# Relational graph layer on one core: type weights turned inside SBUF, the table's zeros written in 18 parts, later edge sets loaded behind the first table stores

## The diff under test

The mixed weights are no longer stored to DRAM and loaded back. Sixteen transfers, one for each type, go from SBUF to SBUF: 16 partitions of 1024 values become 128 rows of 128. SyncE issues five of each half and GpSimd three. The zeros, now for the existing nodes only, are written in 18 parts of at most 32 rows: four when the weights have been turned, and one more with each table tile that is copied. The bases are loaded first, ahead of most of the features. The edges of the later sets are issued between the first table stores. Three of the seven groups of transposed features are copied between table tiles instead of ahead of them, and some steps of VectorE and TensorE change places.

```diff
@@ -89,6 +89,11 @@
 PARTIAL = 5
 EARLY = NB - PARTIAL
 
+FILL = 32
+FILLS = -(-(NODES - EARLY * P) // FILL)
+FILLS_FIRST = 4
+assert FILLS - FILLS_FIRST <= EARLY - 2
+
 RG = 28
 RR = 12
 GU = 4
@@ -102,6 +107,8 @@
 ENDS = [[*range(PB, WIDTH[0], PB), WIDTH[0]], [*range(PB, 4 * PB, PB), *range(4 * PB, WIDTH[1], 8), WIDTH[1]]]
 BATCHES = [len(ends) for ends in ENDS]
 FIRST_SELF = 200
+BY_POOL = 3
+TAIL = 48
 
 
 
@@ -125,7 +132,6 @@
             return ctx.enter_context(nc.semaphore(name))
 
         table = nc.dram_tensor("table", (NB * P * TYPES, D), F32).ap()
-        weights = nc.dram_tensor("weights", (TYPES, D, D), F32).ap()
 
         x_sb = sb("x_sb", [P, NB, D], F32)
         xT = sb("xT", [P, 2, NB, P], F32R)
@@ -292,8 +298,8 @@
         mix_ready = sem("mix_ready")
         wmix_made = sem("wmix_made")
         wmix_copied = sem("wmix_copied")
-        w_stored = [sem(f"w_stored{i}") for i in range(2)]
         w_ready = [sem(f"w_ready{i}") for i in range(2)]
+        w_ready_too = [sem(f"w_ready_too{i}") for i in range(2)]
         xT_made = sem("xT_made")
         xT_copied = sem("xT_copied")
         x_low = sem("x_low")
@@ -360,38 +366,46 @@
         SRC_ALL = 16 * SETS
         REST_ALL = 32 * SETS
 
+        def turn_weights(engine, r, s):
+
+            half, a = divmod(r, TYPES // 2)
+            engine.dma_start(W[:, r * D:(r + 1) * D],
+                             wmix[a * IC:(a + 1) * IC, half, :].rearrange("p (h o) -> p h o", h=IH)).then_inc(s[half], 16)
+
+        def all_turned(engine, half):
+            engine.wait_ge(w_ready[half], 16 * (TYPES // 2 - BY_POOL))
+            engine.wait_ge(w_ready_too[half], 16 * BY_POOL)
+
         @block.sync
         def _(sp):
+            sp.dma_start(bases_sb[:, :, :].rearrange("p h o -> p (h o)"),
+                         bases.rearrange("b (i h) o -> (b i) (h o)", h=IH)).then_inc(bases_loaded, 16)
             load_set(sp, src, src_i, 0, src_loaded[0])
             load_set(sp, dst, dst_i, 0, rest_loaded[0])
             load_set(sp, etype, type_i, 0, rest_loaded[0])
             sp.wait_ge(zero_ready, 1)
-            for lo, hi in ((0, 48), (48, NLAST)):
+            for lo, hi in ((0, TAIL), (TAIL, NLAST)):
                 sp.dma_start(x_sb[lo:hi, NFULL, :], x[NFULL * P + lo:NFULL * P + hi, :]).then_inc(x_loaded[1], 16)
-            rows = weights.rearrange("r (i h) o -> (r i) (h o)", h=IH)
             for half in range(2):
                 sp.wait_ge(wmix_copied, 2 * (half + 1))
-                sp.dma_start(rows[half * P:(half + 1) * P, :], wmix[:, half, :]).then_inc(w_stored[half], 16)
-            for half in range(2):
-                types = slice(half * TYPES // 2, (half + 1) * TYPES // 2)
-                sp.wait_ge(w_stored[half], 16)
-                sp.dma_start(W.rearrange("p (r o) -> p r o", r=TYPES)[:, types, :], weights[types, :, :].rearrange("r i o -> i r o")).then_inc(w_ready[half], 16)
-
-            for i in range(1, SETS):
-                load_set(sp, src, src_i, i, src_loaded[1])
-                load_set(sp, dst, dst_i, i, rest_loaded[1])
-                load_set(sp, etype, type_i, i, rest_loaded[1])
-            sp.wait_ge(pads_ready, SETS + 2)
-            load_end(sp, src, src_i, src_loaded[1])
-            load_end(sp, dst, dst_i, rest_loaded[1])
-            load_end(sp, etype, type_i, rest_loaded[1])
+                for r in range(half * TYPES // 2, (half + 1) * TYPES // 2 - BY_POOL):
+                    turn_weights(sp, r, w_ready)
 
             rows = table.rearrange("(n t) o -> n (t o)", t=TYPES)
             for q in range(NB):
                 sp.wait_ge(y_copied, YC * (q + 1))
                 if q == EARLY:
-                    sp.wait_ge(filled, 16 * PARTIAL)
+                    sp.wait_ge(filled, 16 * FILLS)
                 sp.dma_start(rows[q * P:(q + 1) * P, :], ytile[:, q % RY, :]).then_inc(y_stored[q % RY], 16)
+                if q + 1 < SETS:
+                    load_set(sp, src, src_i, q + 1, src_loaded[1])
+                    load_set(sp, dst, dst_i, q + 1, rest_loaded[1])
+                    load_set(sp, etype, type_i, q + 1, rest_loaded[1])
+                if q + 1 == SETS:
+                    sp.wait_ge(pads_ready, SETS + 2)
+                    load_end(sp, src, src_i, src_loaded[1])
+                    load_end(sp, dst, dst_i, rest_loaded[1])
+                    load_end(sp, etype, type_i, rest_loaded[1])
 
             for s in range(RY):
                 sp.wait_ge(y_stored[s], stored(max(q for q in range(NB) if q % RY == s)))
@@ -442,19 +456,26 @@
 
             rows = table.rearrange("(n t) o -> n (t o)", t=TYPES)
             pool.wait_ge(gath_zero, 1)
-            pool.wait_ge(w_ready[0], 16)
-            pool.wait_ge(w_ready[1], 16)
-            for q in range(EARLY, NB):
-                pool.dma_start(rows[q * P:(q + 1) * P, :], gath[:, 0:TYPES, :].rearrange("p t o -> p (t o)")).then_inc(filled, 16)
+            for half in range(2):
+                pool.wait_ge(wmix_copied, 2 * (half + 1))
+                for r in range((half + 1) * TYPES // 2 - BY_POOL, (half + 1) * TYPES // 2):
+                    turn_weights(pool, r, w_ready_too)
+            for half in range(2):
+                all_turned(pool, half)
+            for f in range(FILLS):
+                if f >= FILLS_FIRST:
+                    pool.wait_ge(y_copied, YC * (f - FILLS_FIRST + 1))
+                lo, hi = EARLY * P + f * FILL, min(EARLY * P + (f + 1) * FILL, NODES)
+                pool.dma_start(rows[lo:hi, :], gath[0:hi - lo, 0:TYPES, :].rearrange("p t o -> p (t o)")).then_inc(filled, 16)
 
             def gather(g):
                 i, t, _ = ORDER[GATHER_AT[g]]
                 nc.gpsimd.indirect_dma_start(
-                    out=gath[:, g % RG, :], out_offset=None, in_=table[:, :],
+                    out=gath[:, g % RG, :], out_offset=None, in_=table[0:NODES * TYPES, :],
                     in_offset=bass.IndirectOffsetOnAxis(ap=sidx[:, i, t:t + 1], axis=0)
                 ).then_inc(gathered[g % RG], 16)
 
-            pool.wait_ge(filled, 16 * PARTIAL)
+            pool.wait_ge(filled, 16 * FILLS)
             for s in range(RY):
                 pool.wait_ge(y_stored[s], stored(max(q for q in range(EARLY) if q % RY == s)))
             pool.wait_ge(need_known, 1)
@@ -482,10 +503,9 @@
         def _(act):
             act.dma_start(coef_bc[:, :, :].rearrange("p r b -> p (r b)"),
                           coefs.rearrange("r b -> (r b)").partition_broadcast(P)).then_inc(coef_loaded, 16)
-            act.dma_start(bases_sb[:, :, :].rearrange("p h o -> p (h o)"),
-                          bases.rearrange("b (i h) o -> (b i) (h o)", h=IH)).then_inc(bases_loaded, 16)
             rows = x[0:NFULL * P, :].rearrange("(q p) f -> p q f", p=P)
             act.dma_start(x_sb[:, 0:4, :], rows[:, 0:4, :]).then_inc(x_loaded[0], 16)
+            act.wait_ge(bases_loaded, 16)
             act.dma_start(wself[:, :], w_self[:, :]).then_inc(wself_loaded, 16)
             act.dma_start(x_sb[:, 4:NFULL, :], rows[:, 4:NFULL, :]).then_inc(x_loaded[1], 16)
 
@@ -504,12 +524,9 @@
             for g in range(YC):
                 copy_x(g)
             for c in range(YC):
-                act.wait_ge(w_ready[c // 2], 16)
+                all_turned(act, c // 2)
                 bank = slice(c * BANK, (c + 1) * BANK)
                 nc.scalar.copy(W_high[:, bank], W[:, bank]).then_inc(w_high, 1)
-            for g in range(YC, XG):
-                copy_x(g)
-            nc.scalar.copy(wselfT[:, :], ps[:, XG - 1, P:2 * P]).then_inc(xT_copied, 1)
 
             for q in range(NB):
                 s = q % RY
@@ -520,6 +537,10 @@
                 for c in range(YC):
                     act.wait_ge(y_made, YC * q + c + 1)
                     nc.scalar.copy(ytile[:, s, c * BANK:(c + 1) * BANK], ps[:, c, :]).then_inc(y_copied, 1)
+                if q % 2 == 1 and YC + q // 2 < XG:
+                    copy_x(YC + q // 2)
+                    if YC + q // 2 == XG - 1:
+                        nc.scalar.copy(wselfT[:, :], ps[:, XG - 1, P:2 * P]).then_inc(xT_copied, 1)
 
             turn = 0
             for i in range(BATCHED, SETS):
@@ -714,7 +735,7 @@
                 n, t = (hi - lo) // 2, TILES[i]
                 buf, earlier = buffer(i, b)
                 if buf == 3:
-                    dve.wait_ge(filled, 16 * PARTIAL)
+                    dve.wait_ge(filled, 16 * FILLS)
                 if earlier is not None:
                     dve.wait_ge(batch_used, earlier + 1)
                 alone = i == 1 and b >= 4
@@ -805,14 +826,14 @@
             count_blocks(0)
             encode(0, WIDTH[0])
             low_part(0)
-            count_down(0)
             for c in range(YC):
                 dve.wait_ge(w_high, c + 1)
                 bank = slice(c * BANK, (c + 1) * BANK)
                 nc.vector.tensor_tensor(W_low[:, bank], W[:, bank], W_high[:, bank], ALU.subtract).then_inc(w_low, 1)
```

(18 more changed lines are left out.)

## The computation

```python
# x (3125, 128) f32; src, dst, edge_type_16 (50000,) int32, edges sorted by dst
# bases (8, 128, 128), coefficients (16, 8), w_self (128, 128), all f32
out = x @ w_self.T
weights = jnp.einsum('rb,bio->rio', coefficients, bases)      # 16 types
row, col = (edge_index[0], edge_index[1])                     # src, dst
xc = x[col]
for r in range(16):
    sel = (edge_type == r)[:, None]
    msg = msg + jnp.where(sel, xc @ weights[r], 0)
out = out.at[row].add(msg)
y = x + out
return (y - mean(y)) / sqrt(var(y) + 1e-5)                    # over the 128 features
```

## Where the time went without the edit

| | |
|---|---|
| median of three runs | 595.26 us |
| profiled execution: time, span | 594.13 us, 592.3 us |
| TensorE busy | 491.8 us (83%) |
| VectorE busy | 367.3 us (62%) |
| ScalarE busy | 328.5 us (55%) |
| GpSimd busy | 386.5 us (65%) |
| the gathers, 385 of them | 374.3 us busy, 972 ns each |
| table stores, 25 of 1 MB | 5.3 us each, issue to landing (median) |
| zeros, 5 of 1 MB | 10.4 us each, issue to landing (median) |
| weights to DRAM and back, 2 of 512 KB each way | 3.7 and 4.8 us each |

### Its profile

How to read it: one execution, slowest core, us unless ns; L and a number is a source line. 1 busy time by engine, 2 the same in 40 slices (tenths; PEclk the granted TensorE clock), 3 DMA queues, 4 the chain that set the end, 5 groups by cost and what they waited for, 6 DMA issues and landing times.

```text
span 592.3 us, 13618 instructions
## 1 busy us (share of the span) xinstructions
PE 491.8 (83%) x3479; PEld 421.7 (71%) x3479; DVE 367.3 (62%) x1364; ACT 328.5 (55%) x788; POOL 386.5 (65%) x410
## 2 busy tenths in 40 slices
PE   7989999666887767678878778877899999999785
PEld 3767788555876555567666767756689999999664
DVE  8987985889999766557857776762423223223252
ACT  3857785000499977500048878770706676663743
POOL 6100005777777777777777777777777777777773
PEclk9899999777798999995677899998659999999956
DMA  7999897411111221111111112111111221122133
GB/s 231 310 420 417 360 372 288 145 54 54 56 48 51 57 56 54 54 55 56 52 55 56 51 55 57 55 52 56 50 55 56 56 56 52 54 55 54 54 85 105
DMA packets 27583, 64.54 MB, mean 109 GB/s; under 512 B 9722, under 2 KB 16484, under 8 KB 23668
## 3 DMA queue, kind: packets, MB, share of 16 engines
q0 software_dynamic: 13040, 30.50, 17.3%
q1 hardware_dynamic: 12778, 30.91, 13.6%
q10 hardware_dynamic: 1690, 2.26, 1.3%
HBM read 29.53 MB, written 34.11 MB: 107 GB/s over the span
## 4 chain that ended last, share of the span: by engine, by line
POOL 34%; PE 27%; issue 13%; DVE 12%; DMA 9%; ACT 4%; POOLq 0%; DVEq 0%
POOL gath L452 34%; PE ps L1052 9%; DMA gath<-table,sidx 6%; PE ps L1056 6%; ACT slotoh L529 3%; PE ps L942 3%; PE ps L943 3%; PE ps L945 3%; DMA table<-ytile 2%; DVE x_sb L799 2%; PE ps L974 1%; DVE rank L662 1%; DVE rank L638 1%; DMA coef_bc<-in_coefs 1%; DVE bases_sb L728 1%
## 5 line engine op out<-in xcount | busy, mean ns | idle before, releaser
L452 POOL DMA_INDIRECT gath<-table,sidx x385 | 374.3, 972 | 186.3 <-issue 104.6
L1052 PE MATMUL ps<-gath,x_sb 128*128 128x128 f32 x1488 | 270.6, 326 | 68.0 <-DMA gath<-table,sidx 38.4
L1052 PEld LDWEIGHTS ps<-gath,x_sb 128*128 128x128 f32 x1488 | 221.7, 222 | 106.3 <-issue 104.7
L799 DVE TENSOR_SCALAR x_sb<-iota_row,srow 128x256 f32<-128x256 f32 x378 | 135.0, 366 | 185.8 <-PE ps L1052 180.2
L529 ACT ACTIVATE slotoh<-bases_sb,code_f 128x128 f16<-128x128 f16 x522 | 160.7, 388 | 133.2 <-DVE tileoh L746 131.1
L1056 PE MATMUL ps<-gath,ytile 128*128 128x128 f32 x650 | 76.3, 278 | 2.5 <-DMA gath<-table,sidx 2.4
L1056 PEld LDWEIGHTS ps<-gath,ytile 128*128 128x128 f32 x650 | 74.4, 194 | 4.0 <-issue 3.7
L538 ACT ACTIVATE ytile<-iota_node,snode 128x3200 f32<-128x3200 f32 x13 | 38.5, 2963 | 64.9 <-PE ps L1056 46.3
L746 DVE TENSOR_SCALAR tileoh<-one_tile,tile_f 128x138 f16<-128x138 f16 (+1 forms) x261 | 71.5, 280 | 0.0
L522 ACT COPY ytile<-ps 128x512 f32<-128x512 f32 x100 | 57.3, 590 | 24.0 <-PE ps L945 11.2
L745 DVE TENSOR_SCALAR bases_sb<-one_slot,slot_f 128x128 f16<-128x128 f16 x261 | 68.1, 263 | 0.1
(11 more groups left out here) (157 smaller groups left out, 308.6 us busy)
## 6 DMA issues: line engine op xcount, KB each, us to landing
table<-ytile SPq DMA_DIRECT2D x25, 1024.0 KB, 5.3
fetch<-table SPq DMA_DIRECT2D x768, 0.5 KB
gath<-table,sidx POOLq DMA_INDIRECT x385, 2.5
table<-gath POOLq DMA_DIRECT2D x5, 1024.0 KB, 10.4
out<-ytile SPq DMA_DIRECT2D x5, 256.0 KB
weights<-ytile SPq DMA_DIRECT2D x2, 512.0 KB, 3.7
ytile<-weights SPq DMA_DIRECT2D x2, 512.0 KB, 4.8
bases_sb<-in_bases ACTq DMA_DIRECT2D x1, 512.0 KB, 5.6
```

What stands on the lines that cost most here:

```text
L452: nc.gpsimd.indirect_dma_start(out=gath[:, g % RG, :], out_offset=None, in_=table[:, :], in_offset=bass.IndirectOffsetOnAxis(ap=sidx[:, i, ...
L799: nc.vector.tensor_scalar(rowoh[:, m % RR, :], iota_row[:, :], srow[:, i, t:t + 1], None, ALU.is_equal).then_inc(rowoh_ready, 1)
L1052: last = nc.tensor.matmul(acc[:, bass.ds(col + c * P, P)], rowoh[:, m % RR, c * P:(c + 1) * P], tile, start=False, stop=False, skip_group_ ...
```

## Forecast, written ahead of the run

GpSimd's gather queue was taken to set the end, a fixed distance behind the first gather, which waits for the table stores. 4 + 3.5 - 1 = 6.5 us earlier gave 588.8 us, 8 times in 10 between 586.3 and 591.8.

## On the chip

The edit cost 1.8% of the run time.

The changed kernel took 603.92 us (median of three runs, 603.83 to 607.81) against 595.26: a ratio of 1.0175, 95% interval 1.0142 to 1.0209. It is 8.7 us slower. The profiled execution has a span of 602.0 us, 9.7 us more than before.

A forecast was written before the change was run, and what follows sets the result against it.

The forecast's parts named there:

- The end stands a fixed distance behind the first gather: Last 480 us, GpSimd's queue of 385 gathers: no gather waits for its buffer longer than its own issue.
- The weights' round trip through DRAM costs 4 us: Before the table tiles: without the trip, ScalarE's first tile copy starts at about 20 instead of 23.96, 4 us earlier.
- A tile and its part of the zeros are 1.31 MB and so 3.1 us at 417 GB/s: Table stores: against a tile pace of about 2.9 us, DMA is slightly slower for 14 tiles; four buffers hide most.
- 3 to 4 of the 6.8 us of waits come back: ScalarE's buffer waits during table stores: spreading out the 5 MB of zeros recovers 3 to 4 us.
- Copying three groups of features between tiles shows as about 1 us: Table stage: about 3 us more ScalarE copying, with ScalarE busy nearly throughout; perhaps 1 us shows as loss.
- The way to the other side: Table stores: 32-partition zeros and small weight pieces slow 14 tiles to 3.5 us; first gather 2 us late, 597 us; slower 0.05.
- 6.5 us off the first gather's start: Sum before the first gather: 4 for the round trip plus 3.5 for store waits minus 1 for feature copies.

## Looking back

### Why the prediction was wrong

I forecast 588.8 us, faster; the kernel took 603.92, slower by 1.75%. The main cause is the source of the zeros: each part of at most 256 KB is read from SBUF partitions 0 to 31. With nothing changed but the partitions (every fourth, 0 to 124, instead of the first 32), the changed kernel took 591.03 us, 0.61% less than the kernel before. And the kernel before, given only zeros from partitions 0 to 31, went from 594.18 to 607.43 us.

1. *The end stands a fixed distance behind the first gather.* Right. From the first gather to the end of the span it was 592.3 - 92.87 = 499.4 us before and 602.0 - 103.89 = 498.1 after, and between 498.1 and 500.1 us in all six further kernels, over a range of 15 us in the gather's start.

2. *The weights' round trip through DRAM costs 4 us.* The size came near: ScalarE starts to copy table tiles at 20.58 us instead of 23.96, 3.4 us earlier. That the trip was what cost them is not shown. In the kernel before, ScalarE waited only 0.9 us for the weights, and what ran on the chain ahead of the first product was a block of 18 filler matmuls:

```profile
ACT W_high L509 <- DMA ytile<-weights: 0.9, 1, 0.9
...
18.47 3.34 PE ps L890 x18
```

The change also runs 4 of these instead of 18 (0.85 us), and has VectorE make the weights' low parts ahead of a sorting step, from 17.73 us instead of 21.31. No run takes the trip away alone.

3. *A tile and its part of the zeros are 1.31 MB and so 3.1 us at 417 GB/s; 3 to 4 of the 6.8 us of waits come back.* This step failed. The rate was read from a stretch in which the stores read 128 partitions, and was used for zeros that read 32 neighbours. Measured, a tile takes 4.04 us while zeros run with it and 2.53 us when they are out, so by the tile pace a part costs 1.5 us, 0.26 MB / 1.5 us = 174 GB/s, where 417 GB/s would make 0.63. By the records of the transfers from 40 to 80 us the part itself takes 1.1 us (237 GB/s, and 386 or 0.7 us from spread partitions), and each store beside it 2.73 us instead of the 2.55 beside spread zeros (384 instead of 411 GB/s); the tile pace puts all the delay on the part. The waits of ScalarE for its buffers grew from 6.8 us to 26.8. With the zeros from 32 spread partitions they were 1.2 us, so there 5.6 of the 6.8 us came back, more than the 3 to 4 forecast. It is not the count of partitions: 64 neighbours (0 to 63) took 604.85 us, 32 spread ones 591.03, all 128 took 592.11. The Trainium skill (SBUF — State Buffer, Door 1: The DMA port swizzle) offers the reason: the partition's number decides the port, 0 to 31 reach 8 of the 16, and 0 to 63 the same 8. By the same map every fourth partition reaches all 16. The three times agree with it; the ports themselves no profile here shows. By the Trainium skill's figure for 0 to 31 (SBUF — State Buffer, the same section: 189 GB/s at 1 MB) an estimate would be 1.4 us a part. The traces here have 1.5 by the tile pace and 1.1 by the transfers' own time.

4. *Copying three groups of features between tiles shows as about 1 us.* It wasn't measured by itself, but the premise was off. ScalarE was not busy nearly all of the stage: in the kernel before it worked 13.78 us of the 20 from 40 to 60 us and 16.18 of the next 20, and a tile's four copies take 2.06 us when TensorE is ahead of them (2.63 is at TensorE's pace). With zeros from spread partitions TensorE was busy all of the 20 us from 20 to 40, in which the three groups were copied, so as far as the profile shows they cost nothing there.

5. *The way to the other side: narrow zeros so slow that a tile takes 3.5 us, the time 597 us.* The direction and the way are what happened, but with 4.04 us a tile and the first gather 11.0 us late instead of 2. Slower had been given a chance of 0.05. What it blamed was in part wrong: it is not the number 32, as 32 spread partitions were fast, and the small weight pieces were still there in the 591.03 us kernel. Which partitions a part reads was open to view in the diff.

6. *6.5 us off the first gather's start, were the zeros not slow.* Too much even so. With the spread zeros the gather came 2.0 us earlier (90.83 against 92.87). The twentieth tile's copy began 4.4 us earlier, in the kernel before and with spread zeros:

```profile
82.75 2.63 ACT L522 COPY ytile<-ps 128x512 f32<-128x512 f32 x4 [0.17 <-PE ps L945]
...
78.33 2.63 ACT L539 COPY ytile<-ps 128x512 f32<-128x512 f32 x4 [0.17 <-PE ps L967]
```

But the DMA engines were then busy without a gap to 86 us (share 1.01, where the kernel before had 0.88 from 60 to 80 us), and the gather came 9.9 us behind the end of that copy instead of 7.5. The first copy, too, came there at 21.51, 2.5 us earlier and not 4. Once the copies are that early, the bytes still to be moved set the end; this is read from the traces, and no run tests it.

The edge loads between the first stores, which the profile made suspect (278 GB/s from 20 to 40 us), had no part in it: ahead of the stores again, in the changed kernel, they gave 605.05 us (ratio 1.0185, 1.0161 to 1.0208, against 1.0175, 1.0142 to 1.0209).

What is not settled: with zeros from all 128 partitions the kernel took 592.11 us, with the edges ahead of the stores besides 591.04, and with 32 spread partitions 591.03; these three are too close for their intervals. Nor is it shown how the 3.4 us of the earlier start divide, why the stores beside narrow zeros are themselves slower (384 against 411 GB/s) is open, and of the neighbours only 0 to 31 and 0 to 63 were tried.

### What to carry to other kernels

Before pricing an SBUF transfer by its bytes, look at which partitions it touches: the rate of stretches with 128-partition stores alone (417 GB/s) was all but kept with 32 spread partitions (415), and not with 0 to 31 (347) or 0 to 63 (341). A filler that may come from anywhere should be read from partitions spread over the whole range, as the time it holds the DMA engines is taken from the stores. And where the DMA share is at 1.0 in two profiles, compare the GB/s beside it: the share says busy, not fast.

### What the runs showed of the hardware

- Parts of 256 KB to DRAM from partitions 0 to 31, mixed with stores of 1 MB, moved at 237 GB/s by the time that they held the DMA engines (174 by the tile's pace), against 386 from every fourth partition; the stores beside them at 384 against 411. The DMA share was 1.00 at 347 GB/s in the one and 1.01 at 415 in the other.
- Partitions 0 to 63 were as slow as 0 to 31 (604.85 and 603.92 us), and 32 spread over all as good as 128 (591.03 and 592.11 us).
- 8 KB pieces from 32 spread partitions and 2 KB pieces from 128 gave times that the intervals don't tell apart (591.03 and 592.11 us).
- Transfers from SBUF to DRAM ran at 415 to 417 GB/s over 20 us stretches (table stores alone, and stores with spread zeros).
- An issue on SyncE's queue that takes 0.43 us when the transfers have room took 2.1 us (23.09 to 25.19) and 2.5 us between the first table stores. It cost nothing in the end: with these loads issued ahead of the stores the kernel took 605.05 us, without that 603.92.
